# Heads of a group in two halves of 64 rows: scores and maxima on 64-row tiles of TensorE

## The chip, the core and the metric

The program runs on one core of a Trainium2 chip. Time is device microseconds of one execution; the kernel before took 1458.33 us (median of 3 runs, 1456.07 to 1460.57). The engines are TensorE (PE: matmuls; PEld: its weight loads), VectorE (DVE), ScalarE (ACT), GpSimdE (POOL) and SyncE (SP, which issues the DMAs). Matmul results land in PSUM, in banks of 512 fp32 columns.

## The reference

A decoder of two layers on four sequences of 512 tokens, 128 features, 16 heads of 8 features. Each step adds its result to x and normalises:

```
x = ln(x + causal linear attention(x))                    # "lin": relu features, running sums
x = ln(x + softmax cross attention(x, ctx, mask of keys)) # "cross 0", 154 keys
x = ln(x + soft mixture of 512 slots(x))
x = ln(x + feature attention(x))                          # exp features, 16 heads
x = ln(x + softmax cross attention(x, ctx, full mask))    # "cross 1", mask per query and key
x = ln(x + two experts of four(x))                        # "expert 0/1": each a softmax self
                                                          # attention of 512 keys and an MLP
```

In the three softmax kinds a row's maximum is taken out of the scores before the exponential: `softmax(q k^T / sqrt(8) + mask) v`.

## The kernel before

**Streams and rounds.** Four sequences run as two rounds of two streams (`psum_0`, `q_st_0`, ... and `psum_1`, ...). Each engine has one program per stream, and each step of it is a `yield`; `ORDER_OF` is a table of digits by engine that says how many steps to take from one stream before the other has its turn, and so fixes the order in every engine's queue. A stream owns four PSUM banks: three rotate among maxima, scores, selects and turns (`holders`, `take_bank`), the fourth gathers the weighed values.

**Stacked rows.** Heads are handled in 4 groups of 4 (`NG`, `GH`). For a group `select_rows` (L872, L873) makes, with two matmuls, 96 rows: the 32 features of its four heads as fp16 high part, low part and high part again, so that one fp16 matmul gives a product with the accuracy of three. ACT copies the query rows to `q_st` (L1282). Of the keys it makes four copies in `k_st`, one per head, each scaled by a column of `colmask` that is zero outside the head's rows (L1286; in "lin" ACT makes one dense copy, L1279, and DVE the four masked ones, L1471). Every score matmul therefore runs over all rows of the group.

**Maxima.** `max_step` (L883 for experts, L889 for the cross attentions, where one matmul holds two heads' 160 keys) writes scores by query; DVE reduces them (L1482, L1486). In cross 1 a second matmul adds the mask to the same bank (L892). `parts` splits the 16 maxima of a group into high and low fp16, `turn_max` (L900) transposes them, and DVE's `m_rows` (L1503) puts them as 8 more rows under `q_st`; fixed rows of `k_st` (L565, loaded once) hold 256 for the right head. The scores then come out with the maximum taken off. In cross 0 one more row of `k_st` holds the key mask, spread by a DMA (L699).

**Scores and weighing.** `score` (L921, mask L924 in cross 1, L930 for the last 32 keys) writes keys by queries, ACT takes the exponential (L1296), and `weigh` (L986) multiplies four heads' weights with values into four 32-column tiles of one bank; ACT copies the result (L1302), PE turns it (L995), DVE divides.

**What overlaps.** While group G is scored, the maxima of group G+1 are made (`steps_beside`), and the other stream does the same a little later.

Of the kernel before, what the change touches and what calls it, by code (L numbers as in the profile page):

```python
# [16 lines left out]
F32 = mybir.dt.float32  # L17
F16 = mybir.dt.float16
# [14 lines left out]
ST = 3 * GH * DH  # L33
MR = ST + 2 * GH
MK = MR + 1
# [13 lines left out]
NORMS = 11  # L49

# [10 lines left out]
class Attention:  # L61
# [3 lines left out]
    def __init__(self, name, kind, before, nk, wq, wk, wv, wo, bq, bk, bv, scale):  # L65
# [19 lines left out]
                       "m_rows": m, "k_masked": 0 if self.has_max else NG,  # L85
# [165 lines left out]
def side_by_side(*programs):  # L251
# [3 lines left out]
    while due:  # L255
# [14 lines left out]
        "22222233222211"  # L270
    ),
    "gpsimd": (
        "11222222221111222241142222222222222244"
    ),
    "tensor": (
        "9112312321111121111111113111111111111111111111111111111111111111131312151121219132112111311221121112"
        "331121112211111111111121133211212311111111111112211113211111431111111312121a112121b12111122111131421"
        "1112111122111125121111211111112111111311125211112211321221111111812111111121211111111211123111111111"
        "1111111111111112112111113311111111111111111111131111111111111112111111121212181215327111115211511112"
        "3322212121212121212373211111112212123111111122111121111111223211111111111221211211111111112111152112"  # L280
        "1111111621134111111111112111113111112111111153223111111111112122211111111111112111111111121111112231"
        "1111111111111131111111111111111111161111111221121211144221221111111111111111111111411111211111111111"
        "2121111111111111112111111111111111111111112111211111111111111111111111111111121111111111121111111111"
        "11211111111211111111111111111122331111111121111311211111122111111111111314131d1311111113111111151111"
        "111111221111f111111133211111211111111121111111111112131317121111111212111131313131713111112111211221"
        "111111111112222111122123111111111111122111131111111111112321111312121e13211112112121b121132121121111"
        "1114111111152121111111231121136111111111143111111131112311112111111181311111112121111111111111111112"
        "111121111211211311111111111113211112111111111111111311111112121216111b1122215131e1111172114211112111"
        "1111212111211111112111113111111121212111111122222111111221132211111121111111111114211211111116111111"
        "2221111111111222111111111112111111121111521111111111531112111111111111222311111111111111221211111111"  # L290
        "1111111111111112311111111111111111111611111112211212111442212211111111111111111111114111112111111111"
        "1121211111111111111121111111111111111111111121112111111111111111111111111111111211111111111211111111"
        "1111211111111211111111111111111122331111111121111311211111122111111111111314131d13111111131111111e"
    ),
    "scalar": (
        "7111371211111111315112111311121131111122112131111141111418116141111111121415316614a11511121111311121"
        "11111131112121111112181112223115e1111112111111112111111111111231111111111312111212312111222121111121"
        "1111111111112121111211111221111112111111141121111112111131111111521111112121211111111212111211111112"
        "12111211111111211111112111112121113111111111113131131b1211111117111211118615211131412121121211221112"
        "4111212221411112191511912132172121111111211811515112121122111231112121111131211112141117111131134111"  # L300
        "2121b13111111111121111111111111111111211131111211111221211111111112121111111111111111111111211121112"
        "1111111211111114112111111211113111111152111111212121111111121211121111111212111211111111211111112111"
        "112121113111111111113131131b121111111c"
    ),
    "vector": (
        "5111111111211121122111111121121111231312113131411111411111111131111111111114111111111111111111121111"
        "1112141214113111512111271551111112114121111113312141211141111111212111111312111111111111111112121121"
        "1515131111211211211152111111118121112111111111111111131212111211111111112111211121121111121111111121"
        "1221111211211111132122111121111221112221111111112111111121113111221111121212111111121112211121121121"
        "1111111111112221211111223121112111211112211211111222111112181714111161125213212131221111211121111111"  # L310
        "1112131214211211414141611111311112112111111111111114121111121416131213111131315519215111621231211113"
        "11414161111131111211211111111111111513111112121713121211223131211121d1321111212112111211131111111111"
# [1532 lines left out]
```

## Time and profile before

| | us |
|---|---|
| time, median of 3 | 1458.33 |
| time of the profiled execution | 1459.14 |
| its span | 1457.2 |
| PE busy | 1256.8 (86%) |
| DVE busy | 925.0 (63%) |
| ACT busy | 732.7 (50%) |
| mean granted clock of TensorE | 0.933 |

The first 66 us load weights and compose matrices; then come two rounds. In the first, lin's scores run from 86.7 us, cross 0's maxima start at 140.7, the slots' logits at 209.4, cross 1's masked maxima at 342.7, and the experts' maxima run from 441.9 to 704.9. A busy PE is one that has a matmul in flight: how long a matmul holds the next one back is read from start to start, in a timeline, and not from its duration.

### The profile page before, as it was taken

The numbers are of one execution on the slowest core, as the hardware profiler recorded it, in microseconds if no ns is written. First come the engines' busy times: TensorE is split into PE (matmuls) and PEld (weight loads), VectorE is DVE, ScalarE is ACT, GpSimd is POOL, SyncE is SP. The second block draws the span as 40 slices with busy tenths as digits, with TensorE's granted clock in tenths as the row PEclk, the third lists the DMA queues.
The fourth block names the chain that finished last, engine by engine and source line by source line (L and its number), as shares of the span: only waits on it lengthen the run. The fifth ranks groups of instructions, "written<-read, shape, count | busy, mean of one in ns | idle before, by whom it ended". The sixth has DMA issues, their size and how long they took to land.

```text
span 1457.2 us, 19651 instructions
## 1 busy us (share of the span) xinstructions
PE 1256.8 (86%) x7316; PEld 599.9 (41%) x7316; DVE 925.0 (63%) x2424; ACT 732.7 (50%) x1361; POOL 85.7 (6%) x85
## 2 busy tenths in 40 slices
PE   5699887999978988999968888978997798999983
PEld 4556333655433222343345533654443222334332
DVE  2286853157647876888478776324664787788744
ACT  0033645424535877776622364352354467777651
POOL 0001000001000000000110100000000000000011
PEclk9998999998997999999978999998898899999996
DMA  7000000000011000000000000000001100000100
GB/s 161 20 18 1 1 0 1 1 0 1 1 35 50 0 1 1 1 17 28 12 26 26 1 1 1 1 0 1 1 1 42 42 1 1 1 1 17 39 0 15
DMA packets 15414, 20.74 MB, mean 14 GB/s; under 512 B 3993, under 2 KB 11677, under 8 KB 15049
## 3 DMA queue, kind: packets, MB, share of 16 engines
q1 hardware_dynamic: 15321, 19.50, 4.9%
q8 instruction: 59, 0.97, 0.3%
q14 instruction: 34, 0.28, 0.1%
HBM read 18.42 MB, written 1.05 MB: 13 GB/s over the span
## 4 chain that ended last, share of the span: by engine, by line
PE 60%; DVE 21%; ACT 9%; issue 4%; POOL 1%; DMA 0%; POOLq 0%; SPq 0%; DVEq 0%; ACTq 0%
PE psum L986 10%; PE psum L921 7%; DVE neg_max L1482 6%; PE psum L883 5%; ACT k_st L1286 3%; DVE neg_max L1486 2%; PE psum L995 2%; PE psum L1086 2%; PE psum L802 2%; PE psum L1077 2%; ACT pt L1296 2%; PE psum L889 2%; DVE stats L1580 2%; PE psum L964 2%; PE psum L872 1%
## 5 line engine op out<-in xcount | busy, mean ns | idle before, releaser
L1296 ACT ACTIVATE pt<-psum 128x512 f32<-128x512 f32 x672 | 372.6, 604 | 192.0 <-PE psum L921 130.2
L1482 DVE TENSOR_REDUCE neg_max<-psum 128x1 f32<-128x512 f32 x512 | 327.2, 685 | 92.0 <-PE psum L883 89.6
L921 PE MATMUL psum<-q_st,k_st 104*128 104x512 f16 (+1 forms) x640 | 223.2, 387 | 17.3 <-DVE neg_max L1482 10.1
L986 PE MATMUL psum<-pt,v 128*32 128x512 f32 (+1 forms) x1536 | 206.4, 613 | 0.0
L883 PE MATMUL psum<-k_st,q_st 96*128 96x512 f16 x512 | 181.0, 401 | 22.7 <-ACT k_st L1286 8.8
L1486 DVE TENSOR_REDUCE neg_max<-psum 128x2 f32<-128x320 f32 x256 | 113.2, 485 | 55.4 <-PE psum L892 39.1
L1286 ACT ACTIVATE k_st<-psum,colmask 96x160 f16<-96x160 f32 (+1 forms) x256 | 116.1, 536 | 43.2 <-PE psum L873 43.1
L921 PEld LDWEIGHTS psum<-q_st,k_st 104*128 104x128 f16 (+1 forms) x640 | 60.7, 98 | 150.8 <-DVE neg_max L1482 46.4
L751 POOL TENSOR_TENSOR rstd<-var,half 128x4 f32<-128x4 f32 x44 | 44.8, 1019 | 1135.3 <-DVE var L1572 1135.3
L883 PEld LDWEIGHTS psum<-k_st,q_st 96*128 96x128 f16 x512 | 47.6, 99 | 135.0 <-issue 37.4
L1302 ACT COPY o_sb<-psum 128x512 f32<-128x512 f32 x80 | 47.4, 592 | 81.8 <-PE psum L964 51.1
L889 PE MATMUL psum<-k_st,q_st 105*128 105x320 f16 (+1 forms) x256 | 73.8, 312 | 11.2 <-DVE neg_max L1486 6.4
L1260 ACT COPY heads_T<-psum 128x512 f32<-128x512 f32 x36 | 21.2, 589 | 95.5 <-PE psum L802 95.5
L1282 ACT CAST q_st<-psum 96x512 f16<-96x512 f32 x80 | 46.7, 586 | 41.5 <-PE psum L873 40.5
L986 PEld LDWEIGHTS psum<-pt,v 128*32 128x32 f32 (+1 forms) x1536 | 32.0, 108 | 70.4 <-issue 52.5
L995 PE MATMUL psum<-eye,o_sb 128*128 128x128 f32 x320 | 50.3, 280 | 7.7 <-ACT o_sb L1302 7.5
L1511 DVE TENSOR_TENSOR pt<-psum,causal 128x512 f32<-128x512 f32 x64 | 42.4, 685 | 11.4 <-PE psum L916 11.2
L995 PEld LDWEIGHTS psum<-eye,o_sb 128*128 128x128 f32 x320 | 36.2, 142 | 31.4 <-issue 22.4
L889 PEld LDWEIGHTS psum<-k_st,q_st 105*128 105x128 f16 (+1 forms) x256 | 24.4, 99 | 57.7 <-DVE neg_max L1486 19.6
L802 PE MATMUL psum<-eye,heads 128*128 128x128 f32 x128 | 22.5, 304 | 20.2 <-DVE heads L1531 12.3
L1636 DVE TENSOR_REDUCE nmax<-psum 128x1 f32<-128x512 f32 x32 | 21.9, 690 | 28.2 <-PE psum L1119 17.8
L892 PE MATMUL psum<-bias_q,bigeye 128*128 128x320 f16 x128 | 38.9, 311 | 0.0
(235 smaller groups left out, 1848.6 us busy)
## 6 DMA issues: line engine op xcount, KB each, us to landing
ew<-in_ew SPq DMA_DIRECT2D x8, 578.0 KB, 4.2
er<-in_er SPq DMA_DIRECT2D x8, 384.0 KB, 4.4
ein<-in_ew SPq DMA_DIRECT2D x8, 193.0 KB, 2.3
x_T<-in_x_T SPq DMA_DIRECT2D x4, 256.0 KB, 3.0
x<-in_x SPq DMA_DIRECT2D x4, 256.0 KB, 3.1
out<-x SPq DMA_DIRECT2D x4, 256.0 KB, 2.4
w_a<-in_w_a SPq DMA_DIRECT2D x1, 768.0 KB
rows<-in_rows SPq DMA_DIRECT2D x1, 576.0 KB
```

The lines of the kernel that those rows point to most:

```text
L802: last = tr(bank[:, i * P:(i + 1) * P], src[:, i, 0:D], eye[:, :])
L883: mm(out[:, 0:a.nk], w.q_st[0:ST, G, qt * P:(qt + 1) * P], w.k_st[0:ST, G, g, 0:a.nk], start=True, stop=True).then_inc(w.max_scored, 1)
L889: last = mm(out, w.q_st[0:K, G, qt * P:(qt + 1) * P], w.k_st[0:K, G, g:g + 2, 0:SKP], start=True, stop=a.kind == "cross_key")
L921: last = mm(out, w.k_st[0:K, G, g, kt * P:(kt + 1) * P], w.q_st[0:K, G, :], start=True, stop=a.kind != "cross_full")
L986: last = mm(w.p[32 * g:32 * g + 32, 3, :], w.v[k0:k1, kt, c:c + 32], w.pt[k0:k1, u % 2, 0 if rest else g, :], start=kt == 0, stop=kt == a. ...
L995: last = tr(bank[k][:, qt * P:(qt + 1) * P], w.o_sb[:, G % 2, qt * P:(qt + 1) * P], eye[:, :])
L1282: copy(w.q_st[0:ST, G, :], w.bank[a.bank_of("select", i)][0:ST, :]).then_inc(w.stacked, 1)
L1286: last = actv(w.k_st[0:ST, G, g, 0:a.nk], w.bank[a.bank_of("select", i)][0:ST, 0:a.nk], ACT.Identity, scale=colmask[0:ST, g:g + 1])
L1296: actv(w.pt[:, u % 2, g, :], bank, ACT.Exp).then_inc(w.weighted, 1)
L1302: copy(w.o_sb[:, G % 2, :], w.bank[3]).then_inc(w.o_out, 1)
L1482: V.tensor_reduce(w.neg_max[:, G, qt, g:g + 1], w.bank[a.bank_of("max", n)][:, 0:a.nk], AX.X, ALU.max, negate=True).then_inc(w.reduced, 1)
L1486: V.tensor_reduce(w.neg_max[:, G, qt, g:g + 2], w.bank[a.bank_of("max", n)][:, 0:2 * SKP].rearrange("p (j k) -> p j k", j=2), AX.X, ALU.ma ...
```

## The change

The four heads of a group are laid out in two halves of 64 rows: heads 0 and 1 of the group in rows 0 to 51, heads 2 and 3 in rows 64 to 115. Each half holds two heads' 16 features three times (48 rows) and 4 rows for the maxima; cross 0 uses a 53rd row for the key mask. A score or maximum matmul reads one half, so its tile of TensorE is 64 rows by 128 columns, at row 0 or row 64, where it was 128 by 128. `k_st` has two masked copies in place of four (one for each head of a pair, in both halves at once).

With it: the rows of 256 come from the bias of the same ACT instruction, and the key mask from one more matmul into the select's bank (`mask_row`, one row), so the loads of `krows` and `bigrow`, a memset and the mask's DMA go. The turned maxima now lie in both halves: DVE copies 4 rows of the first half and ACT 4 rows of the second (`m_rows` twice). `m_parts` is 128 wide, so its transposes are full tiles. In lin a score bank holds one half's two heads for two chunks, and weighing waits for two tiles. Heads are taken in the orders 0, 2, 1, 3 for maxima and 2, 0, 3, 1 for scores. The table of turns is new on all five engines.

```diff
-ST = 3 * GH * DH
-MR = ST + 2 * GH
-MK = MR + 1
+HALF = P // 2
+MR = 4 * DH
+MK = 2 * 3 * DH + 4
+MAX_HEAD, SCORE_HEAD = (0, 2, 1, 3), (2, 0, 3, 1)
@@ Attention
-    def rows(self, with_max):
-        if self.kind == "cross_key":
-            return MK
-        return MR if self.has_max and with_max else ST
+    def rows(self, a):
+        return slice(HALF * a, HALF * a + MK + (self.kind == "cross_key"))
@@ ORDER_OF (first line of "scalar")
-        "7111371211111111315112111311121131111122112131111141111418116141111111121415316614a11511121111311121"
+        "5111223711111122511111121121131111421211212212224111112123111513111154212454126121171171221211151131"
@@ SyncE
-                                 (s0.k_st[ST:MR, :, :, :], t["krows"]), (s1.k_st[ST:MR, :, :, :], t["krows"]),
-                                 (s0.q_st[MR:MK, :, :], t["bigrow"]), (s1.q_st[MR:MK, :, :], t["bigrow"]),
+                                 (mask_row[:, :], t["mask_row"]),
...
-                        sp.dma_start(w.k_st[MR:MK, :, :, 0:SKP].rearrange("p a b k -> p (a b) k"),
-                                     w.bias_k[:, :].unsqueeze(1).to_broadcast([1, H, SKP])).then_inc(w.ctx_loaded, 16)
@@ TensorE
-                        mm(out, sel[:, 1, G, :], lo[:, 0:n], start=False, stop=True).then_inc(w.selected, 1)
+                        last = mm(out, sel[:, 1, G, :], lo[:, 0:n], start=False, stop=not masked)
+                        if masked:
+                            last = mm(out, mask_row[:, :], w.bias_k[:, :], start=False, stop=True)
+                        last.then_inc(w.selected, 1)
...
-                            qt, g = i // GH, i % GH
-                            mm(out[:, 0:a.nk], w.q_st[0:ST, G, qt * P:(qt + 1) * P], w.k_st[0:ST, G, g, 0:a.nk],
+                            qt, g = i // GH, MAX_HEAD[i % GH]
+                            rows_ = a.rows(g // 2)
+                            mm(out[:, 0:a.nk], w.q_st[rows_, G, qt * P:(qt + 1) * P], w.k_st[rows_, G, g % 2, 0:a.nk],
...
-                        last = mm(out, w.q_st[0:K, G, qt * P:(qt + 1) * P], w.k_st[0:K, G, g:g + 2, 0:SKP],
+                        last = mm(out, w.q_st[rows_, G, qt * P:(qt + 1) * P], w.k_st[rows_, G, :, 0:SKP],
                                   start=True, stop=a.kind == "cross_key")
                         if a.kind == "cross_full":
                             last = mm(out, bigeye[:, :], bias_q[:, qt, :].unsqueeze(1).to_broadcast([P, 2, SKP]),
...
-                            last = tr(w.bank16[k][ST:MR, qt * P:(qt + 1) * P], w.m_parts[:, qt, :, :], eye16[:, :])
+                            last = tr(w.bank16[k][:, qt * P:(qt + 1) * P], w.m_parts[:, qt, :], eye16[:, :])
...
-                            kt, g = divmod(tile, GH)
-                            last = mm(out, w.k_st[0:K, G, g, kt * P:(kt + 1) * P], w.q_st[0:K, G, :],
+                            kt, g = tile // GH, SCORE_HEAD[tile % GH]
+                            out, rows_ = bank[k], a.rows(g // 2)
+                            last = mm(out, w.k_st[rows_, G, g % 2, kt * P:(kt + 1) * P], w.q_st[rows_, G, :],
@@ ScalarE
-                        for g in range(GH):
-                            last = actv(w.k_st[0:ST, G, g, 0:a.nk], w.bank[a.bank_of("select", i)][0:ST, 0:a.nk], ACT.Identity,
-                                        scale=colmask[0:ST, g:g + 1])
+                        for j in range(2):
+                            last = actv(w.k_st[:, G, j, 0:a.nk], w.bank[a.bank_of("select", i)][:, 0:a.nk], ACT.Identity,
+                                        scale=pairmask[:, j:j + 1], bias=k_col[:, j:j + 1])
...
+                    def m_rows(G):
+                        act.wait_ge(w.m_turned, a.past("m_turned") + G + 1)
+                        copy(w.q_st[HALF + MR:HALF + MR + 4, G, :], w.bank16[a.bank_of("turn", G)][HALF + MR:HALF + MR + 4, 0:S]).then_inc(w.m_rows, 1)
@@ VectorE
-                            for g in range(GH):
-                                last = V.tensor_scalar(w.k_st[0:ST, G, g, 0:a.nk], w.k_dense[0:ST, G, 0:a.nk],
-                                                       colmask[0:ST, g:g + 1], None, ALU.mult)
+                            for j in range(2):
+                                last = V.tensor_scalar(w.k_st[:, G, j, 0:a.nk], w.k_dense[:, G, 0:a.nk],
+                                                       pairmask[:, j:j + 1], None, ALU.mult)
...
-                        V.tensor_copy(w.q_st[ST:MR, G, :], w.bank16[a.bank_of("turn", G)][ST:MR, 0:S])\
-                            .then_inc(w.m_rows, 1)
+                        V.tensor_copy(w.q_st[MR:MR + 4, G, :], w.bank16[a.bank_of("turn", G)][MR:MR + 4, 0:S]).then_inc(w.m_rows, 1)
```

How the order of instructions changes, at two places. First TensorE, among the experts of the first round, before: L883 makes maxima, L921 scores, L986 weighs, L995 turns outputs; the number after a name is the stream.

```order
L883 MATMUL psum_0<-k_st_0,q_st_0 128x512
L921 MATMUL psum_1<-q_st_1,k_st_1 128x512
L921 MATMUL psum_0<-q_st_0,k_st_0 128x512
L986 MATMUL psum_1<-pt_1,v_1 32x512 x4
L995 MATMUL psum_1<-eye,o_sb_1 128x128 x4
L883 MATMUL psum_1<-k_st_1,q_st_1 128x512
L921 MATMUL psum_1<-q_st_1,k_st_1 128x512
L883 MATMUL psum_1<-k_st_1,q_st_1 128x512
```

All maxima and scores here are tiles of 128 rows. After the change, in the same part of the program (maxima are L887, scores L925, weighing L992, turns L1001; L859 is a projection):

```order
L887 MATMUL psum_0<-k_st_0,q_st_0 128x512
L925 MATMUL psum_0<-q_st_0,k_st_0 128x512
L925 MATMUL psum_1<-q_st_1,k_st_1 128x512
L887 MATMUL psum_0<-k_st_0,q_st_0 128x512
L992 MATMUL psum_1<-pt_1,v_1 32x512 x4
L1001 MATMUL psum_1<-eye,o_sb_1 128x128 x4
L925 MATMUL psum_0<-q_st_0,k_st_0 128x512
L887 MATMUL psum_1<-k_st_1,q_st_1 128x512
L925 MATMUL psum_1<-q_st_1,k_st_1 128x512
L859 MATMUL psum_0<-x_T_0,ein_0 128x512
```

The seven maxima and scores in this piece begin, from the top, at rows 0, 64, 0, 64 (then come the weighing and the turns) and 0, 0, 64: there are neighbours in different halves, neighbours in one half, and neighbours of other tile shapes. The kinds of work are the same; which stands next to which is decided by the table.

Second ScalarE in cross 0 of the first round, before: L1286 makes masked key copies, L1282 query rows, L1296 exponentials.

```order
L1296 ACTIVATE pt_0<-psum_0 128x512
L1286 ACTIVATE k_st_1<-psum_1,colmask 96x160 x4
L1296 ACTIVATE pt_0<-psum_0 128x512
L1282 CAST q_st_1<-psum_1 96x512
L1286 ACTIVATE k_st_1<-psum_1,colmask 96x160 x4
L1296 ACTIVATE pt_0<-psum_0 128x512
L1282 CAST q_st_1<-psum_1 96x512
L1296 ACTIVATE pt_0<-psum_0 128x512 x3
```

After (key copies are L1295, query rows L1289, exponentials L1312, and L1301 is the new copy of turned maxima):

```order
L1289 ACTIVATE q_st_1<-psum_1,pairs 128x512
L1295 ACTIVATE k_st_1<-psum_1,pairs 128x160 x2
L1312 ACTIVATE pt_0<-psum_0 128x512
L1289 ACTIVATE q_st_1<-psum_1,pairs 128x512
L1312 ACTIVATE pt_0<-psum_0 128x512
L1301 COPY q_st_1<-psum_1 4x512
L1301 COPY q_st_0<-psum_0 4x512
L1312 ACTIVATE pt_0<-psum_0 128x512 x3
L1312 ACTIVATE pt_1<-psum_1 128x512 x2
```

Four key copies became two, and the copies L1301 stand between the exponentials, in a queue that takes its instructions in order.

## Rows read from the trace of the kernel before

**Rows 1.** The page's first part: busy time of each engine over the whole span.
```profile
PE 1256.8 (86%) x7316; PEld 599.9 (41%) x7316; DVE 925.0 (63%) x2424; ACT 732.7 (50%) x1361; POOL 85.7 (6%) x85
```

**Rows 2.** The page's chain that ended last, by engine and by line.
```profile
PE 60%; DVE 21%; ACT 9%; issue 4%; POOL 1%; DMA 0%; POOLq 0%; SPq 0%; DVEq 0%; ACTq 0%
PE psum L986 10%; PE psum L921 7%; DVE neg_max L1482 6%; PE psum L883 5%; ACT k_st L1286 3%; DVE neg_max L1486 2%; PE psum L995 2%; PE psum L1086 2%; PE psum L802 2%; PE psum L1077 2%; ACT pt L1296 2%; PE psum L889 2%; DVE stats L1580 2%; PE psum L964 2%; PE psum L872 1%
```

**Rows 3.** Four stretches: start:end, length, busy us (instructions) by engine, granted clock.
```profile
345.00:420.00 75.00, 72.24 (x476) 34.90 (x475) 46.13 (x140) 41.06 (x86) 3.21 (x3) 0.97 0.00 1
441.00:752.00 311.00, 279.49 (x1455) 105.70 (x1456) 234.42 (x520) 208.11 (x380) 18.09 (x17) 0.93 0.05 14
139.00:205.00 66.00, 57.17 (x364) 22.48 (x366) 47.45 (x150) 40.86 (x90) 3.21 (x3) 0.97 0.00 1
455.00:470.00 15.00, 14.41 (x40) 4.29 (x38) 14.31 (x27) 7.49 (x14) 0.00 (x0) 0.65 0.01 1
```

**Rows 4.** The chain by line: experts (441:752), cross 1 (345:420), cross 0 (139:205).
```profile
by line: PE psum L986 16.0%; DVE neg_max L1482 14.3%; PE psum L883 13.4%; PE psum L921 13.2%; ACT k_st L1286 4.8%; PE psum L1077 4.1%; PE psum L1086 3.7%; ACT pt L1296 3.0%; issue 3.0%; DVE xn L1587 2.0%; PE psum L995 1.7%; PE psum L802 1.7
...
by line: issue 18.4%; PE psum L986 15.7%; PE psum L889 11.9%; PE psum L892 10.1%; PE psum L921 8.9%; PE psum L924 7.9%; PE psum L1233 4.4%; PE psum L995 2.9%; PE psum L900 2.9%; POOL rstd L751 2.7%; PE psum L930 2.6%; PE psum L928 2.5%; DVE
...
by line: DVE neg_max L1486 27.4%; PE psum L986 16.1%; PE psum L995 5.3%; PE psum L921 4.7%; issue 3.9%; DVE x L1587 3.3%; DVE q_st L1503 3.3%; PE psum L889 3.0%; PE psum L930 2.8%; PE psum L1064 2.7%; ACT o_sb L1302 2.7%; DVE stats L1580 2.
```

**Rows 5.** PE's instructions in cross 1: start us, length us, line, operation.
```profile
371.55 0.39 PE L900 MATMUL psum<-eye,m_parts 128*8 128x128 f16 x4
371.87 0.31 PE L889 MATMUL psum<-k_st,q_st 96*128 96x320 f16 x1
372.01 0.30 PE L892 MATMUL psum<-bias_q,bigeye 128*128 128x320 f16 x1
372.15 0.30 PE L889 MATMUL psum<-k_st,q_st 96*128 96x320 f16 x1
372.29 0.30 PE L892 MATMUL psum<-bias_q,bigeye 128*128 128x320 f16 x1
```

**Rows 6.** Instructions of PE in the experts, four heads' weighing among them.
```profile
567.46 0.60 PE L883 MATMUL psum<-k_st,q_st 96*128 96x512 f16 x2
567.89 0.38 PE L921 MATMUL psum<-q_st,k_st 104*128 104x512 f16 x1
568.20 1.06 PE L986 MATMUL psum<-pt,v 128*32 128x512 f32 x8
569.20 0.61 PE L883 MATMUL psum<-k_st,q_st 96*128 96x512 f16 x2
```

**Rows 7.** Weight loads that waited: for whom, us in total, times, longest.
```profile
PEld psum L921 <- DVE neg_max L1482: 46.4, 93, 2.0
PEld psum L921 <- issue: 38.1, 61, 1.6
PEld psum L883 <- issue: 37.4, 67, 1.7
PEld psum L883 <- ACT pt L1296: 28.0, 52, 2.4
PEld psum L883 <- DVE neg_max L1482: 27.5, 53, 1.6
```

**Rows 8.** Groups by line and shape: busy us, mean ns, idle before, releaser.
```profile
L1286 ACT ACTIVATE k_st<-psum,colmask 96x512 f16<-96x512 f32 x128 | 76.8, 686 | 17.3 <-PE psum L873 17.2
L1286 ACT ACTIVATE k_st<-psum,colmask 96x160 f16<-96x160 f32 x128 | 39.3, 387 | 26.0 <-PE psum L873 25.9
L1471 DVE TENSOR_SCALAR k_st<-pt,colmask 96x512 f16<-96x512 f16 x64 | 18.0, 343 | 1.5 <-ACT pt L1279 1.4
L1503 DVE COPY q_st<-psum 8x512 f16<-8x512 f16 x64 | 27.1, 429 | 5.7 <-PE psum L900 3.9
L1352 ACT COPY hid<-psum 2x512 f16<-2x512 f16 x8 | 4.5, 565 | 6.3 <-PE psum L1111 6.3
```

**Rows 9.** DMA issues by tile: queue, count, KB each, median us to landing.
```profile
k_st<-bias_k SPq DMA_DIRECT2D x4, 5.0 KB, 1.8
```

More of the change, by code:

```diff
@@ L279 @@
[L279 to L288, printed above, removed]
@@ L389, in __init__ @@
         self.kp = self.hid
+        self.m_part = [self.m_parts[:, :, :].rearrange("p t (a r) -> p t a r", a=2)[:, :, :, MR + 2 * i:MR + 2 * i + 2] for i in range(2)]
         self.k_dense = self.pt[:, 1, 0:2, :].rearrange("p a b -> p (a b)").bitcast(F16)\
@@ L870, in select_rows @@
                         n, hi, lo, sel = (a.nk, w.k_hi, w.k_lo, select) if keys else (S, w.q_hi, w.q_lo, select_q)
-                        out = bank[take_bank("select", i)][0:ST, 0:n]
+                        out, masked = bank[take_bank("select", i)][:, 0:n], keys and a.kind == "cross_key"
                         mm(out, sel[:, 0, G, :], hi[:, 0:n], start=True, stop=False)
-                        mm(out, sel[:, 1, G, :], lo[:, 0:n], start=False, stop=True).then_inc(w.selected, 1)
+                        last = mm(out, sel[:, 1, G, :], lo[:, 0:n], start=False, stop=not masked)
+                        if masked:
+                            last = mm(out, mask_row[:, :], w.bias_k[:, :], start=False, stop=True)
+                        last.then_inc(w.selected, 1)
                     def max_step(n):
@@ L911, in score @@
                                 pe.wait_ge(w.k_masked, a.past("k_masked") + G + 1)
[L912 removed]
                         if a.kind == "causal":
[L914 to L916 removed]
+                            rows_ = a.rows(tile % 2)
+                            for n in range(4):
+                                j, chunk = n % 2, slice((tile // 2 * 2 + n // 2) * P, (tile // 2 * 2 + n // 2 + 1) * P)
+                                last = mm(bank[k][:, n * P:(n + 1) * P], w.k_st[rows_, G, j, chunk], w.q_st[rows_, G, chunk],
                                           start=True, stop=True)
                         elif a.self_keys or tile < GH:
[L919 to L921 removed]
+                            kt, g = tile // GH, SCORE_HEAD[tile % GH]
+                            out, rows_ = bank[k], a.rows(g // 2)
+                            last = mm(out, w.k_st[rows_, G, g % 2, kt * P:(kt + 1) * P], w.q_st[rows_, G, :],
                                       start=True, stop=a.kind != "cross_full")
@@ L1310, in attention @@
                             take(w, a.round, w.k_tok, w.bank[a.bank_of("keys", 0)], "keys lin")
+                    if a.has_max:
+                        yield a.place_max(a.msteps + 1)
+                        m_rows(0)
                     for G in range(NG):
                         for tile in range(a.tiles):
+                            if tile and a.has_max and a.follows("turn", G, tile - 1):
+                                yield at(f"{a.name} group {G}", tile / a.tiles)
+                                m_rows(G + 1)
                             for i in a.select_beside(G, tile):
```

171 lines of the change are left out of this document (95 added, 76 removed).

## The prediction

> **What bounds the kernel now.** I read the busy line first: PE 86%, DVE 63%, ACT 50% [rows 1]. The chain says the same: 60% PE, 21% DVE, 9% ACT [rows 2]. No engine bounds the whole span, so the stretches decide [rows 3]. The change bears on the attentions with a softmax. In cross 1 (345 to 420 us) PE is busy 72.24 of 75 us, and the chain there is almost only PE lines: L986, L889, L892, L921, L924 [rows 4]. Among the experts (441 to 752) PE is busy 279.49 of 311 us, DVE 234.42, ACT 208.11, and the chain mixes PE (L986 16.0%, L883 13.4%, L921 13.2%) with DVE's maxima (14.3%) and ACT's key copies (4.8%). Cross 0 (139 to 205) hangs on DVE's maxima (27.4%). So a microsecond of PE is worth nearly one in cross 1, somewhat less among the experts, and little in cross 0.
>
> Two prices of PE are read from start to start. Matmuls of 512 columns follow at 0.215 us (two L883 at 567.46, the next L921 at 567.89, half of 0.43), those of 320 columns at 0.14 [rows 5, 6]. Where the tile shape changes it takes longer: from L921 (128x128) at 567.89 to L986 (128x32) at 568.20 is 0.31, so 0.095 on top. The other direction agrees: four L900 (128x8) start at 371.55, and at 128 columns each (a quarter of 0.215, 0.054) L889 would follow at 371.77; it starts at 371.87, 0.10 later.
>
> **The change part by part.** The sum is made against the profiled execution, 1459.14 us (span 1457.2), 0.8 above the median 1458.33.
>
> 1. *Halves side by side.* The new tiles are 64 rows high. Counted over the changed program's order, 352 disjoint neighbours of 512 columns lie in different halves, nearly all among the experts, and 53 with 320 columns in cross 0. If the second runs beside the first, it saves a whole step: 352 x 0.215 = 75.7 us. The trace of before shows no such pair. From below the bound is nothing: no row excludes that they run one after the other. From above it is the whole: the nearest row is L986, where eight records for four column tiles take 1.06 us together [rows 6], so tiles of the array do run beside each other. I take concurrency as real, being nearer to that row, but not every pair finds both banks free. The program has 512 maxima L883 and 640 scores L921, 1152 together. In the five largest rows 93 + 61 + 67 + 52 + 53 = 326 of their weight loads waited for a bank or in the queue [rows 7]; with the smaller rows, not shown, about a third. Two thirds of 75.7 is 50 us.
>
> The Trainium skill (TensorE: Matmul & The Clock Gate, Measured speedup vs the span model) has four 32-row tiles at 3.07 times the speed of one after the other; no run here shows it yet. By that alone all 352 pairs would count, and it is rival B.
>
> 2. *Changes of tile shape.* Selects, projections, output turns and the turns of maxima stay 128 by 128; maxima and scores no longer are. Counted over the order, the tile shape changes 827 times before and 1448 times after. Among the experts it is 308 and 509: 201 x 0.095 = +19 us. In cross 1 it is 142 and 468, because each maximum and score there is a 64-row matmul followed by a 128-row mask matmul into the same bank (L889, L892, L889, L892 now 0.14 apart) [rows 5]: 326 x 0.095 = +31. In cross 0 it is 108 and 179: +7. Elsewhere 23: +2.
>
> The Trainium skill (TensorEngine Tiling (Array Packing), Key Properties) says that changing the tiling mode, and not merely the tile, drains the engine. The trace agrees, with 0.095 us each [rows 6]; priced by that rule alone, with no gain from pairs, the sum comes out at rival C's end without overlap, 1491 us.
>
> 3. *What of it reaches the end.* Experts: 19 - 50 = -31 on PE. DVE stands at 234 of 311 us there and takes over part of the chain, so I count four fifths: -25. Cross 1: no pairs, PE nearly always busy, 0.85 of 31 = +26. Cross 0: two thirds of 53 x 0.14 is -5, against +7, on a chain that is DVE's: +1. The rest: +2, and DVE's masked copies in lin halve (64 to 32 of 343 ns, 11 us [rows 8], of which little ends a wait): 0 together.
>
> 4. *Key copies on ACT.* 128 of 686 ns and 128 of 387 ns [rows 8] become half as many: 43.9 + 24.8 = 69 us less ACT work. On the chain they have 3% of 1457.2 [rows 2], 44 us, mostly at the start of an attention, where four in a row stand between the select and the first maximum. Half of it is 22. What is late next is the query copy behind them, already there, and then DVE, so I take 0.8: -17.5. Bounds 0 and -22.
>
> 5. *Maxima's rows on ACT.* 64 copies of 4 by 512 fp16 from PSUM. The nearest rows are ACT's copy of 2 by 512 (565 ns) and DVE's of 8 by 512 (429 ns) [rows 8]. ACT's load rises by 64 x 0.565 = 36 us, which leaves it 33 lighter than before. The first score of a group now waits for both copies, and ACT's stands behind exponentials. If each came later by the difference of the two, it would be 64 x 0.136 = 9; among the experts the turn is made two tiles ahead, so that half is hidden: +4, bounds 0 and, with one exponential ahead each time, about +40.
>
> 6. *Costed at nothing.* The mask's DMA (1.8 us to landing, four times [rows 9]) lies under lin's work; if it were waited for, its going would give 7 us. The four loads that go and the two that come stand in the first 66 us, where PE has its own matmuls to do. The memset of four small rows, the extra mask matmul in cross 0 (16 of 160 columns) and the wider query copies lie under DVE's maxima; without that cover they are about 2 us.
>
> Sum: -25 + 26 + 1 + 0 - 17.5 + 4 = -11.5, so 1459.1 - 11.5 = 1447.6, forecast 1448 us. The new table of turns is not costed: both tables fit their own kernel, and I know of no row that says which fits better; it is in the width.
>
> **Rivals.**
>
> *B: all pairs run side by side.* For it speaks that among the experts two thirds of the loads wait for nobody, and with the banks emptied in the same rhythm a pair that is free once is free together. Against it: DVE needs 234 us of the 311 and would end more waits. Experts then 0.8 x (19 - 75.7) = -45, key copies -22, the rest as above (26 + 0 + 4): -37, 1422 us.
>
> *C: slower, the changes of shape win.* The mechanism is one: neighbours in different halves seldom start together, since the first of them drains a bank that the second has to wait for, while the 0.095 us at each change is paid whatever the banks do. Place: experts. Without any overlap the terms are 15 (0.8 of 19) + 26 + 4 (cross 0) - 17.5 + 4 = +31.5. Full overlap is worth 0.8 x 75.7 = 61 among the experts and some 3 in cross 0. So it decides at half: when fewer than half of the pairs run together, the kernel is slower. With a quarter the time is 1459 + 31.5 - 16 = 1475, with none 1491. For it speaks that the order does not put halves in turn on purpose: 527 neighbours lie in different halves, 647 in the same.
>
> *D: the clock.* Where DVE holds PE up the granted clock falls: 0.65 from 455 to 470 us [rows 3], which mixes its two levels, 1.2 and 2.4 GHz. A PE with less to do among the experts may be granted less. Over the whole span 0.933 means that 13% of it (two times 0.067) ran at the lower level. If 30 us more of the experts did, at a PE that is occupied half the time, it costs 15 us: 1463.
>
> That the change doesn't do what it says would be 64-row tiles that are not formed; the changed matmuls read 52 and 53 rows from row 0 or 64, so I leave it out.
>
> **Chances.** Forecast A 0.45 (own range 1435 to 1460), B 0.20, C 0.27, D 0.08. The range for 8 in 10 reaches from 1412 (B with a table that helps) to 1488 (C almost without overlap). A measurement tells 0.3%, 4.4 us, from no change. Faster, below 1454: all of B and two thirds of A, with a little of D: 0.52. Same, to 1463: the rest of A for the most part, and some of C and D: 0.16. Slower: most of C, half of D, the edge of A: 0.32.
>
> **What would show it.** In the new profile, two 512-column matmuls in different halves that start within some 0.05 us of each other, among the experts, prove step 1; their count against 352 tells A, B and C apart. Step 2: in cross 1 the mask matmul stands 0.23 us and not 0.14 behind its partner, and the stretch from the first masked maximum to the last grows by about 13 us a round. Step 4: key copies in pairs of about 1.2 us in place of 2.4, and their share of the chain halved. Step 5: ACT waiting for the turn of maxima, or PE's first score waiting for ACT's copy. The forecast is wrong if the halves run one after the other, if a 64-row tile has another price per step than 0.215, or if the new order opens waits that none of these lines names.

## The result and the profile after

The changed kernel takes 1473.91 us (median of 4 runs, 1468.10 to 1480.61) against 1457.54 of the kernel before beside it: 1.0111 times as long, 95% interval 1.0062 to 1.0160. It is slower by 16 us, where 1448 (faster) was forecast; the time lies inside the range of 1412 to 1488. The profiled execution took 1476.37 us, span 1474.5, mean granted clock 0.891 against 0.933. Of the runs below one (1544.99 us, in the fourth experiment, 1.7% above the fastest of its kernel) was in a slower state and is left out.

The page of the changed kernel, busy line and chain, which answer to [rows 1, 2]:

```profile
PE 1293.7 (88%) x7332; PEld 568.0 (39%) x7332; DVE 920.8 (62%) x2390; ACT 706.8 (48%) x1281; POOL 86.2 (6%) x85
...
PE 65%; DVE 20%; ACT 5%; issue 4%; POOL 1%; DMA 0%; POOLq 0%; DVEq 0%; SPq 0%
PE psum L992 11%; DVE neg_max L1504 7%; PE psum L925 6%; PE psum L887 4%; PE psum L893 3%; PE psum L1001 3%; PE psum L1083 2%; PE psum L801 2%; PE psum L1092 2%; PE psum L896 2%; ACT pt L1312 2%; PE psum L872 2%; PE psum L970 2%; DVE stats L1601 2%; PE psum L964 2%
```

PE is busy 37 us longer though it has almost the same matmuls; DVE and ACT are busy less. ACT's share of the chain fell from 9% to 5% and the key copies (L1295) no longer stand in its list; PE's rose from 60% to 65%. The profile's line of the granted clock, in 40 slices of tenths, first of the kernel before, then of the changed one:

```profile
PEclk9998999998997999999978999998898899999996
```

```profile
PEclk9985788997998599999788978999999779999897
```

The fourth slice (111 to 147 us) fell from 8 to 5, and the fourteenth (479 to 516) from 9 to 5. Three stretches of the changed kernel (columns as in [rows 3]), one before and one in the first of these slices, and one in the second; then one of the kernel before in lin, the stage of the first:

```profile
94.00:104.00 10.00, 9.34 (x107) 5.29 (x105) 7.06 (x15) 2.15 (x4) 0.00 (x0) 0.85 0.01 2
104.00:154.00 50.00, 48.18 (x358) 30.12 (x355) 21.25 (x55) 5.86 (x10) 2.19 (x2) 0.50 0.00 1
480.00:510.00 30.00, 27.94 (x70) 5.70 (x68) 27.69 (x52) 10.79 (x18) 0.00 (x0) 0.50 0.01 2
```

```profile
104.00:124.00 20.00, 20.00 (x274) 13.47 (x273) 14.46 (x31) 2.93 (x5) 0.00 (x0) 1.00 0.01 2
```

In lin of the first round the clock falls while PE is busy 9.34 of 10 us; then PE is busy 48.18 of 50 us, at 0.50, the lower level of 1.2 GHz, throughout. Before, a PE as busy stood at 1.00. At the start of the experts another 30 us pass at the lower level. Span times (1 - clock) times 2 gives the time at that level: 195 us before, 321 after.

The tiles of 64 rows do not always bring this about. In lin of the second round the changed kernel has the same matmuls, and a stretch of it stands at the upper level:

```profile
820.00:830.00 10.00, 9.77 (x132) 6.03 (x130) 7.30 (x16) 1.17 (x2) 0.00 (x0) 1.00 0.01 2
```

Why the clock fell in the one round and not in the other, no run shows.

The stages, from the mean first maximum or score of the two streams to that of the next stage (at the end, to the end of the span), in us (W is the second experiment below, the kernel before with the new turns; F the sixth, the changed kernel with tiles of 128 rows):

| | before | W | changed | F |
|---|---|---|---|---|
| lin, rounds 1 and 2 | 53.0, 53.3 | 52.3, 55.2 | 71.4, 56.4 | 51.1, 55.9 |
| cross 0 to cross 1 | 205.4, 203.5 | 195.9, 193.2 | 204.5, 198.7 | 195.2, 192.7 |
| cross 1 to experts | 97.5, 104.0 | 102.4, 103.6 | 110.9, 109.3 | 94.1, 94.1 |
| experts to the end of the round | 328.1, 318.8 | 331.9, 314.2 | 326.2, 305.1 | 323.2, 307.0 |

The halves do run side by side. PE among the experts of the changed kernel (columns as in [rows 5]):

```profile
567.04 0.39 PE L887 MATMUL psum<-k_st,q_st 52*128 52x512 f16 x1 [0.99 <-ACT k_st L1295]
567.04 0.39 PE L925 MATMUL psum<-q_st,k_st 52*128 52x512 f16 x1
567.62 0.39 PE L887 MATMUL psum<-k_st,q_st 52*128 52x512 f16 x1 [0.19 <-ACT hid L1279]
567.62 0.39 PE L925 MATMUL psum<-q_st,k_st 52*128 52x512 f16 x1
```

L887 and L925 start at the same time, which no row of before shows. Counted over the trace, 263 of the 352 pairs of 512 columns start within 0.05 us of each other, 50 more overlap in part; of the 53 with 320 columns 20 do. The changes of shape cost what was said, too. In cross 1:

```profile
399.92 0.31 PE L896 MATMUL psum<-bias_q,bigeye 128*128 128x320 f16 x1
400.16 0.31 PE L893 MATMUL psum<-k_st,q_st 52*128 52x320 f16 x1
400.40 0.31 PE L896 MATMUL psum<-bias_q,bigeye 128*128 128x320 f16 x1
```

A score and its mask now stand 0.24 us apart, not 0.14 [rows 5]. Of what the pairs saved, part became waits for DVE; the weight loads that waited, and the chain by line among the experts (474 to 760 us), answering to [rows 7] and [rows 4]:

```profile
PEld psum L925 <- DVE neg_max L1504: 64.2, 115, 1.7
PEld psum L887 <- DVE neg_max L1504: 40.2, 66, 3.1
```

```profile
by line: DVE neg_max L1504 17.9%; PE psum L992 17.4%; PE psum L887 12.0%; PE psum L925 11.0%; ACT pt L1312 4.4%; PE psum L1083 4.3%; issue 3.4%; PE psum L1092 3.2%; PE psum L1001 2.4%; PE psum L872 2.2%; DVE stats L1601 2.1%; PE psum L873 1
```

Scores waited for DVE's maxima 115 times and 64.2 us, where they did 93 times and 46.4 us before, and DVE's maxima lead the chain with 17.9% in place of 14.3%. The experts are only 6 and 9 us shorter than in W. The key copies and the new copy of maxima, by form (answering to [rows 8]):

```profile
L1295 ACT ACTIVATE k_st<-psum,pairs 128x512 f16<-128x512 f32 x64 | 46.4, 781 | 21.7 <-PE psum L873 21.6
L1295 ACT ACTIVATE k_st<-psum,pairs 128x160 f16<-128x160 f32 x64 | 27.1, 481 | 26.4 <-PE psum L873 17.0 <-PE psum L875 9.3
L1301 ACT COPY q_st<-psum 4x512 f16<-4x512 f16 x64 | 36.9, 577 | 31.1 <-PE psum L904 30.0
```

A key copy of 128 rows with a bias takes 781 ns where one of 96 rows took 686, so ACT's key copies fell from 116.1 us to 73.5, by less than the half assumed.

### The profile page after: what moved, and what is told of

The parts are those of the page before. It is cut to its first block, busy times and chain, and to the rows that moved or that the text cites. A ratio compares the mean times of both kernels' runs of the same rounds, so it can differ in the third digit from the quotient of the medians.

```text
span 1474.5 us, 19563 instructions
## 1 busy us (share of the span) xinstructions
PE 1293.7 (88%) x7332; PEld 568.0 (39%) x7332; DVE 920.8 (62%) x2390; ACT 706.8 (48%) x1281; POOL 86.2 (6%) x85
## 4 chain that ended last, share of the span: by engine, by line
PE 65%; DVE 20%; ACT 5%; issue 4%; POOL 1%; DMA 0%; POOLq 0%; DVEq 0%; SPq 0%
PE psum L992 11%; DVE neg_max L1504 7%; PE psum L925 6%; PE psum L887 4%; PE psum L893 3%; PE psum L1001 3%; PE psum L1083 2%; PE psum L801 2%; PE psum L1092 2%; PE psum L896 2%; ACT pt L1312 2%; PE psum L872 2%; PE psum L970 2%; DVE stats L1601 2%; PE psum L964 2%
## 5 line engine op out<-in xcount | busy, mean ns | idle before, releaser
L1312 ACT ACTIVATE pt<-psum 128x512 f32<-128x512 f32 x672 | 369.8, 605 | 165.0 <-PE psum L925 98.8
L1504 DVE TENSOR_REDUCE neg_max<-psum 128x1 f32<-128x512 f32 x512 | 323.1, 684 | 58.1 <-PE psum L887 56.4
L925 PE MATMUL psum<-q_st,k_st 52*128 52x512 f16 (+1 forms) x640 | 212.4, 407 | 15.5 <-DVE neg_max L1504 10.2
L992 PE MATMUL psum<-pt,v 128*32 128x512 f32 (+1 forms) x1536 | 215.2, 639 | 0.2
L887 PE MATMUL psum<-k_st,q_st 52*128 52x512 f16 x512 | 176.0, 429 | 18.0 <-DVE neg_max L1504 8.8
L925 PEld LDWEIGHTS psum<-q_st,k_st 52*128 52x128 f16 (+1 forms) x640 | 49.5, 95 | 145.2 <-DVE neg_max L1504 64.2
L1295 ACT ACTIVATE k_st<-psum,pairs 128x512 f16<-128x512 f32 (+1 forms) x128 | 73.5, 631 | 48.1 <-PE psum L873 38.6
L887 PEld LDWEIGHTS psum<-k_st,q_st 52*128 52x128 f16 x512 | 40.1, 96 | 137.2 <-issue 44.9
L893 PE MATMUL psum<-k_st,q_st 53*128 53x320 f16 (+1 forms) x256 | 75.0, 340 | 6.2 <-ACT q_st L1291 2.5
L1001 PE MATMUL psum<-eye,o_sb 128*128 128x128 f32 x320 | 56.0, 302 | 6.5 <-ACT o_sb L1318 6.5
L992 PEld LDWEIGHTS psum<-pt,v 128*32 128x32 f32 (+1 forms) x1536 | 31.7, 110 | 63.3 <-issue 45.5
L1291 ACT CAST q_st<-psum 128x512 f16<-128x512 f32 x64 | 37.4, 588 | 36.4 <-PE psum L873 36.1
L1001 PEld LDWEIGHTS psum<-eye,o_sb 128*128 128x128 f32 x320 | 38.1, 151 | 40.6 <-issue 34.6
L1301 ACT COPY q_st<-psum 4x512 f16<-4x512 f16 x64 | 36.9, 577 | 31.1 <-PE psum L904 30.0
L1550 DVE RECIPROCAL rden<-psum 128x16 f32<-128x16 f32 x48 | 12.2, 255 | 58.5 <-PE psum L1001 58.2
L893 PEld LDWEIGHTS psum<-k_st,q_st 53*128 53x128 f16 (+1 forms) x256 | 21.7, 96 | 65.0 <-issue 24.0
```

The costliest lines, as they stand in the source:

```text
L887: mm(out[:, 0:a.nk], w.q_st[rows_, G, qt * P:(qt + 1) * P], w.k_st[rows_, G, g % 2, 0:a.nk], start=True, stop=True).then_inc(w.max_scored, 1)
L893: last = mm(out, w.q_st[rows_, G, qt * P:(qt + 1) * P], w.k_st[rows_, G, :, 0:SKP], start=True, stop=a.kind == "cross_key")
L925: last = mm(out, w.k_st[rows_, G, g % 2, kt * P:(kt + 1) * P], w.q_st[rows_, G, :], start=True, stop=a.kind != "cross_full")
L992: last = mm(w.p[32 * g:32 * g + 32, 3, :], w.v[k0:k1, kt, c:c + 32], w.pt[k0:k1, u % 2, 0 if rest else g, :], start=kt == 0, stop=kt == a. ...
L1001: last = tr(bank[k][:, qt * P:(qt + 1) * P], w.o_sb[:, G % 2, qt * P:(qt + 1) * P], eye[:, :])
L1295: last = actv(w.k_st[:, G, j, 0:a.nk], w.bank[a.bank_of("select", i)][:, 0:a.nk], ACT.Identity, scale=pairmask[:, j:j + 1], bias=k_col[:, ...
```

## The experiments

Times are medians, each beside runs of the kernel before (1455.4 to 1457.2 us). Where an edit shifts lines by one or two, the rows show the shifted number.

**1 and 2: shapes and turns exchanged.** The changed code with the old table, and the code before with the new table (`ORDER_OF` alone, on all engines; the first line of "vector" stands for it, in the first of the two):

```diff
-        "5311113111121111112222112222112312111121421132112121311111113211111111151111111111213413111111111411"
+        "5111111111211121122111111121121111231312113131411111411111111131111111111114111111111111111111121111"
```

> The halves of the changed kernel with the turns of the kernel before (the new ACT copies of turned maxima stand ahead of the next step of their stream; ten pairs of neighbouring steps on PE and ACT had to change places). Theory T (the new table of turns brings the two streams into step, PE pauses and runs long at the lower clock): the granted clock comes back to 0.92 or more from 0.891, lin's stretch of the first round shrinks from 71 us (mean start of lin's scores to mean start of cross 0's maxima) to about 55, and the time is 1440 to 1455 us. Theory S (the 64-row tiles themselves pull the clock down and the shape changes cost): the clock stays near 0.89, the time stays at 1465 to 1480.

> The kernel before (tiles of 128 rows, four key copies) with the turns of the changed kernel (less the steps it does not have). Theory T: the clock falls from 0.933 to about 0.90 and the time rises to 1470 to 1490 us, since the loss is the table's. Theory S: clock about 0.93 and 1455 to 1465 us, since the table is not what loses.

Measured: 1623.19 us (1.1124, 1.1077 to 1.1172; clock 0.827), and 1449.07 (0.9955, 0.9939 to 0.9971; clock 0.940). Theory T falls: the new table gains 8 us for whole tiles, and the old one, adapted as said, is far worse for halves. What slows the kernel is in the code, not in the table. In that theory S is right; both times lie outside what it gave.

**3: no change of shape in cross 1.** Half of the mask is left out, here for the maxima and in the same way for the scores.

```diff
-                            last = mm(out, bigeye[:, :], bias_q[:, qt, :].unsqueeze(1).to_broadcast([P, 2, SKP]),
+                            m_ = slice(HALF * half, HALF * half + HALF)
+                            last = mm(out, bigeye[m_, :], bias_q[m_, qt, :].unsqueeze(1).to_broadcast([HALF, 2, SKP]),
```

> The changed kernel, with the mask matmuls of cross 1 on the 64 rows of their own half in place of 128 rows (the other half of the mask is left out), so that a score and its mask have one tile shape. Theory C1 (shape changes in cross 1 cost what their count says): about 320 changes fewer, the mask stands 0.14 us behind its partner and not 0.24, cross 1 (mean start of its maxima to mean start of the experts') falls by about 13 us a round from 111 and 109, and the time by 20 to 26 us to about 1450. Rival (cross 1 is longer for its turns or its clock): under 8 us.

Measured: 1442.14 us (0.9899, 0.9882 to 0.9916), 32 below the changed kernel; cross 1 takes 94.6 and 94.1 us. The clock did not move (0.892). The mask stands 0.15 us behind its partner:

```profile
400.19 0.31 PE L893 MATMUL psum<-k_st,q_st 52*128 52x320 f16 x1
400.34 0.30 PE L897 MATMUL psum<-bias_q,bigeye 64*128 64x320 f16 x1
```

Counted over the traces, 275 changes of shape went (1448 to 1173), 26 us at 0.095. But the edit does a second thing: 80 neighbours in cross 1 now start within 0.05 us of each other, where in the changed kernel, with a mask of 128 rows after each score, no score or mask did. So the 32 us are not the changes alone. The table parts the two: F has no pairs, and its cross 1 takes 94.1 us twice, 32 less in all than the changed kernel's. It has 358 changes fewer there, 34 us at 0.095, and only 3 us less at the lower level. So the changes of shape cost cross 1 about 32 us.

**4 and 12: key copies twice.** A second pair into a spare tile ahead of each pair, once in the changed kernel, once with all tiles on 128 rows.

```diff
                         for j in range(2):
+                            actv(w.k_more[:, G, j, 0:a.nk], w.bank[a.bank_of("select", i)][:, 0:a.nk], ACT.Identity,
+                                 scale=pairmask[:, j:j + 1], bias=k_col[:, j:j + 1])
+                        for j in range(2):
```

> The changed kernel, with each pair of key copies on ACT preceded by a second pair into a spare tile: as much ACT time in key copies as before the change. Theory K (the copies that went were on the path, as forecast): +15 to +22 us, about 1493. Rival (they were hidden, ACT stands at 48%): under 6 us.

> The kernel with every maximum and score on 128 rows (each adds up two heads; 1406 us), with each pair of key copies on ACT preceded by a second pair into a spare tile, so that ACT makes four as before the change. Theory K+ (the two key copies that went are worth some 40 us, twice what was forecast, whatever the clock does): 1440 to 1452 us at a clock still at 0.94 or more. Rival (they are worth the forecast 17.5, and the 61 us that doubling them cost on 64-row tiles was mostly clock): 1418 to 1428.

Measured: 1530.51 us (median of three, 1519.70 to 1540.12; 95% interval 1.0422 to 1.0518; clock 0.869), 57 above the changed kernel (61 if the run that is left out is counted in), more than either theory gave; and 1453.61 (0.9984, 0.9967 to 1.0001; clock 0.945), 47 above the sixth, which is near theory K+ and far from its rival. So on tiles of 128 rows 74 us of key copies cost 47. The clock moves a little, 0.953 to 0.945: 28 us more stand at the lower level, which cost PE up to 14 of the 47. The page's chain, first of the sixth, then of the twelfth:

```profile
PE 63%; DVE 23%; ACT 4%; issue 4%; POOL 1%; DMA 0%; POOLq 0%; DVEq 0%; SPq 0%
PE psum L992 11%; PE psum L925 8%; DVE neg_max L1504 8%; PE psum L887 5%; DVE neg_max L1508 3%; PE psum L1083 2%; PE psum L1001 2%; PE psum L1092 2%; PE psum L801 2%; PE psum L970 2%; DVE stats L1601 1%; PE psum L1070 1%; PE psum L893 1%; PE psum L964 1%; PE psum L872 1%
```

```profile
PE 59%; DVE 18%; ACT 13%; issue 4%; POOL 1%; DMA 0%; POOLq 0%; DVEq 0%; SPq 0%
PE psum L993 9%; PE psum L926 7%; DVE neg_max L1508 6%; PE psum L888 4%; ACT k_more L1295 4%; ACT k_st L1299 3%; ACT pt L1316 3%; PE psum L1084 2%; PE psum L1002 2%; DVE neg_max L1512 2%; PE psum L1093 2%; PE psum L802 2%; PE psum L894 2%; PE psum L873 2%; PE psum L971 2%
```

The spare copies (L1295) and the real ones (L1299) now hold 7% of the chain, and ACT's exponentials (L1316, 3%) appear beside them: they come later behind the copies. ACT holds 13% in place of 4. As a price the share is too high here: nine points are 130 us, and the time rose by 47.

**5, 6 and 7: tiles of 128 rows.** In lin alone, everywhere, and everywhere but among the experts. Each such score adds up two heads; number, columns and order of instructions stay. The edit shown is the seventh's; the fifth asks for the kind "causal", the sixth for nothing.

```diff
     def rows(self, a):
+        if self.expert is None:
+            return slice(0, P)
         return slice(HALF * a, HALF * a + MK + (self.kind == "cross_key"))
```

> The changed kernel with lin's scores on all 128 rows (each then adds up two heads; number, columns and order of the instructions are the same). Theory S (tiles of 64 rows leave the clock low once it has fallen): the 50 us at the lower clock in lin of the first round go, lin there falls from 71 to about 53 us, and the time by 15 to 20 to about 1456. Rival L (lin lost through the new banks of two chunks and the wait for two tiles): under 5 us, lin stays near 70.

> The changed kernel with every maximum and score on all 128 rows (each then adds up two heads), all else as changed: two key copies, ACT's copies of maxima, the new turns. Theory S: no stretch of 30 us at the lower clock, mean clock 0.93 or more, and a time below that of whole tiles with four key copies and these turns (1449), 1415 to 1445. Rival R (the loss lies in what came along: ACT's copies of maxima, wider copies, lin's banks): 1460 or more.

> The changed kernel with 64-row tiles among the experts alone; lin and the cross attentions read all 128 rows (each score then adds up two heads). Theory S with a gain from pairs: faster than the kernel with all tiles on 128 rows by 5 to 25 us, since 327 pairs of 0.215 us outweigh 201 changes of shape and the lower clock there. Rival: the clock takes it back, within 5 us of it or slower.

Measured: 1451.61 us (0.9963, 0.9931 to 0.9994; clock 0.914), 1406.15 (0.9651, 0.9627 to 0.9675; clock 0.953), 1411.45 (0.9710, 0.9667 to 0.9753; clock 0.931). The height of the tiles alone makes 1406 into 1474. In the fifth, lin of the first round takes 52.6 us and not 71.4; a stretch of it, at 0.96 in place of 0.50:

```profile
104.00:144.00 40.00, 35.34 (x366) 23.90 (x366) 26.91 (x78) 10.77 (x20) 4.40 (x4) 0.96 0.01 2
```

And the start of the experts, with 128 rows (the sixth), then with 64 (the seventh):

```profile
433.00:465.00 32.00, 25.99 (x88) 6.60 (x87) 29.65 (x56) 13.81 (x23) 0.00 (x0) 0.84 0.02 7
```

```profile
433.00:465.00 32.00, 29.94 (x80) 6.63 (x79) 29.61 (x55) 11.43 (x19) 0.00 (x0) 0.52 0.03 9
```

With 64 rows PE is busy 4 us more and the clock stands near its lower level. The experts' halves, with 255 pairs side by side, end 5 us behind whole tiles, which the intervals do not separate: the gain of 5 to 25 did not come, as the rival had it. By the traces, the pairs save 255 x 0.215 = 55 us of PE; against that stand 259 more changes of shape among the experts, 25 us, and 58 us more at the lower level there, which cost PE up to 29.

**8: no pairs.** Every maximum and score reads rows 0 to 51 (the wrong heads for half of them).

```diff
-        return slice(HALF * a, HALF * a + MK + (self.kind == "cross_key"))
+        return slice(0, MK + (self.kind == "cross_key"))
```

> The changed kernel with every maximum and score on rows 0 to 51 (heads 2 and 3 of a group read the rows of heads 0 and 1), so that no two run side by side while the changes of shape stay. If the pairs are worth what they save on PE (327 x 0.215 = 70 us, four fifths on the path), +56 us to about 1530. Rival (the pairs are hidden behind DVE's maxima and the clock): under 20 us. A third possibility, that tiles side by side themselves draw the clock down: the clock rises above 0.92 and the time falls.

Measured: 1556.15 us (1.0665, 1.0644 to 1.0686; clock 0.854), 82 above the changed kernel. The pairs save 263 x 0.215 = 57 us on PE (the 327 of the expectation held 64 that are the four-head matmuls of the last 32 keys). Without them 134 us more stand at the lower level; no run parts the two. A stretch of experts:

```profile
1225.00:1300.00 75.00, 74.20 (x207) 16.80 (x205) 49.16 (x88) 34.16 (x58) 0.00 (x0) 0.50 0.00 1
```

75 us at the lower level, with PE busy 74.20.

**11: the price by itself.** Rows of 512-column fp16 matmuls behind the kernel's end:

```diff
+                lower, upper, whole = slice(0, MK), slice(HALF, HALF + MK), slice(0, P)
+                sections = ([whole] * 480, [lower] * 480, [lower, upper] * 480, [lower, whole] * 160,
+                            [lower, upper, whole, whole] * 100)
```

> The changed kernel, and behind its end five rows of fp16 matmuls of 512 columns on TensorE alone, each after some 12 us of rest: 480 on 128 rows; 480 on 64 rows, all in one half; 960 on the two halves in turn; 320 on 64 and 128 rows in turn; 400 on lower, upper, 128, 128 rows in turn. At full clock each would take about 100 us. Theory X (it is the changes of tile shape that leave the clock low): the first three rise to the full clock soon after their start, the last two stay at the lower one for longer or for good. Theory Y (it is the height of 64 rows): the second row stays low, the first and the third rise, the fourth and fifth are between. Theory Z (neither: only pauses of PE lower it): all five rise alike.

Measured (one run, 2173.6 us in all): 105.6, 204.3, 105.0, 172.3 and 87.4 us from the first to the last start. One stretch of 20 us within each, in that order:

```profile
1500.00:1520.00 20.00, 20.00 (x95) 9.06 (x93) 0.00 (x0) 0.00 (x0) 0.00 (x0) 1.00 0.00 1
1600.00:1620.00 20.00, 20.00 (x48) 6.96 (x47) 0.00 (x0) 0.00 (x0) 0.00 (x0) 0.50 0.00 1
1820.00:1840.00 20.00, 20.00 (x188) 8.70 (x186) 0.00 (x0) 0.00 (x0) 0.00 (x0) 1.00 0.00 1
1940.00:1960.00 20.00, 20.00 (x38) 3.83 (x37) 0.00 (x0) 0.00 (x0) 0.00 (x0) 0.50 0.00 0
2120.00:2140.00 20.00, 20.00 (x95) 4.85 (x94) 0.00 (x0) 0.00 (x0) 0.00 (x0) 1.00 0.00 1
```

Theory Y holds for the first three rows; of the other two, which it put between, the fourth stayed low and the fifth rose. TensorE is busy without a pause in each stretch; it rises to the upper level within 5 us on 128 rows and on two halves side by side, and stays at the lower one for the whole 204 us on one half. Changes of shape don't keep it down by themselves: the fifth row has two in each four matmuls and runs at 1.00, while the fourth, where no half has a partner, stays at 0.50. Its matmuls follow at 0.54 us: 0.427, as in the second row, and 0.11 for the change. The Trainium skill (TensorE: Matmul & The Clock Gate, What's actually happening) says that the gate opens with how busy PE has been lately. Here the second row is as busy as the first, 20.00 of 20 us, and stays shut, so by the measurement being busy is not enough. The Trainium skill (TensorE: Matmul & The Clock Gate, Measured speedup vs the span model) puts matmuls on tiles side by side at the time of one and about 4 ns for each further tile. The trace agrees for two halves: 960 took 105.0 us where 480 matmuls on 128 rows took 105.6.

**9 and 10: versions that compute the reference.** Whole tiles with two key copies: ACT copies a group's queries in two instructions, each half into a tile of its own whose other rows stay zero. In the tenth the experts (`halves`) keep their halves and their one copy.

```diff
+        self.q_z = sb(name("q_z"), [P, 2, NG, S], F16)
...
+    def q_of(self, w, a):
+        return w.q_st if self.halves else w.q_z[:, a, :, :]
...
+                            if a.halves:
                                 copy(w.q_st[:, G, :], w.bank[a.bank_of("select", i)]).then_inc(w.stacked, 1)
+                                return
+                            for h in range(2):
+                                r = slice(HALF * h, HALF * h + HALF)
...
+                                    last = copy(w.q_z[r, h, G, :], w.bank[a.bank_of("select", i)][r, :])
+                            last.then_inc(w.stacked, 1)
```

> A version that computes the reference: the changed kernel, but ACT copies a group's queries in two instructions, each half into a tile of its own whose other 64 rows stay zero, so that every maximum and score reads all 128 rows (one tile shape) with only two masked key copies. ACT has 80 copies of 0.588 us more than the kernel with two heads added up (1406): 47 us of ACT work. Theory S (the tile height was the loss, the rest of the change a gain): 1415 to 1436 us, faster than before (1457) and than whole tiles with four key copies and these turns (1449), clock 0.94 or more. Rival (queries copied twice cost on the path what keys copied four times did): 1445 or more.

> The same with 64-row tiles kept among the experts (no second query copy there), whole tiles in lin and the cross attentions. If the experts' pairs pay for their shape changes and clock once the second query copies are spared there: 5 to 15 us under the version with whole tiles everywhere. Rival (as with two heads added up, where the experts' halves lost 5 us): within 5 us of it or slower.

Measured: 1435.82 us (0.9862, 0.9841 to 0.9882; clock 0.940) and 1421.60 (0.9759, 0.9740 to 0.9778; clock 0.925). Both beat both kernels. The second wins by 14: it spares 32 query copies, and what its experts' halves give up is less than that. In the ninth half of each query tile is zero and the clock is still at 0.940: zeros in the rows did not lower it.

## Why the prediction was wrong

The measured steps from before to after: the table -8 (1456.7 to 1449.1), all else but the height of the tiles -43 (1449.1 to 1406.2), the height +68 (1406.2 to 1473.9). Point by point:

1. *Halves side by side* was right: two thirds of 352 were forecast to run together, 263 did (three quarters).
2. *Changes of tile shape* were right: 0.24 us in place of 0.14, and about 32 us in cross 1, where +26 was forecast.
3. *What of it reaches the end* failed. The sum has no term for the granted clock ("The rest: +2, ... 0 together" for lin, "+1" for cross 0), and it counts four fifths of the experts' gain ("-25"). What the height cost is read from the table, the changed kernel less F, both rounds, with the forecast in brackets: lin +21 (0), cross 0 to cross 1 +15 (+1), cross 1 +32 (+26), experts +1 (-25). That is +69 for terms that add up to +2. Lin of the first round lost 20 us, and the fifth experiment gave 22 back with 128 rows there. Among the experts the pairs formed, but the seventh experiment shows no gain from them; by the sums there, changes of shape and the lower level took it away. Of some 190 us more at the lower level than in F, 55 lie in lin, 59 from cross 0 to cross 1 and 75 among the experts. They cost PE up to 95; how much of that reaches the end is measured for lin alone. Over the whole kernel the pairs (57 us on PE) fall short of the 730 more changes of shape than in F (69).

   Rival D had a term for the clock, 0.08 and 15 us, and a part of the place, but from a cause that did not occur: a PE held up by DVE. PE was busy 48.18 of 50 us in lin and 27.94 of 30 at the start of the experts. A PE that is busy at a low clock was there to be seen in [rows 3] (0.65 at 455 to 470 us, PE 14.41 of 15); I put it down to waiting.
4. *Key copies on ACT*, -17.5 with a bound of -22, may be too small; how much is open. The change spared 42.6 us of copies (116.1 to 73.5). In the twelfth 74 us of copies cost 47, or 33 without what the clock can have cost, and with them exponentials come on the chain, which wait behind them on ACT. In that proportion the 42.6 are worth 19 to 27 us, an estimate. The step of -43 holds other edits as well; the sum has -17.5 + 4 = -13.5 for it. By the table, W less F, it lies in cross 1 (8 and 10 us) and among the experts (9 and 7), and no run parts it further.
5. *Maxima's rows on ACT*: 64 copies of 577 ns took 36.9 us, as forecast; their +4 was not isolated.
6. The table was "not costed", since "both tables fit their own kernel". It was worth 8 us for the kernel before and 149 for the halves (1623 against 1474, the old one adapted), so that it was no detail.

Rival C named the sign and nearly the time, 1475, but its mechanism, pairs that seldom start together, did not occur: that it came near is luck, and so is that the time lies inside the range.

## What to carry to other kernels

A matmul on half the rows can cost the clock of its whole stretch: read the granted clock there, and give the matmul a partner in the other half or leave it whole. Where copies stand on the chain in front of an in-order engine's other work, price what waits behind them too, by adding copies and not by their share. Change the shape of tiles stage by stage: halves paid beside a spared copy among the experts, and nowhere else here.

## What was not expected of the hardware

TensorE, busy without a pause for 204 us on 64 rows, stayed at 1.2 GHz (0.427 us a matmul); two halves in turn ran at 2.4 GHz (0.109 us each). Row tiles in different halves started within 0.05 us of each other in 263 places, in 247 of them within 0.01. A bias and 32 more rows together made ACT's copy of 512 columns 95 ns longer (686 to 781).
